# Near scores of the next attention step moved from the head of that step to a place behind its far scores

**Profiler page.** How to read it: one execution, slowest core, us unless ns; L and a number is a source line. 1 busy time by engine, 2 the same in 40 slices (tenths; PEclk the granted TensorE clock), 3 DMA queues, 4 the chain that set the end, 5 groups by cost and what they waited for, 6 DMA issues and landing times.

```text
span 541.9 us, 14978 instructions; the slowest of 8 cores (531.2 to 541.9 us)
## 1 busy us (share of the span) xinstructions
PE 434.6 (80%) x5446; PEld 338.5 (62%) x5446; DVE 336.9 (62%) x760; ACT 306.6 (57%) x736; POOL 273.0 (50%) x426
## 2 busy tenths in 40 slices
PE   0967369948298988998899997899989988898764
PEld 0524269615166766877777776777777866776543
DVE  7768075478166667477665765667657576485416
ACT  1355043445165676577666675677667667586722
POOL 6000001654757575556646666465666655388801
PEclk9966567865577897899999999999999999898958
DMA  7378968289765765978686878775848747464872
GB/s 219 137 203 272 294 166 213 62 225 168 221 190 159 210 164 162 284 220 202 175 220 196 199 200 259 227 233 143 262 152 238 234 115 231 114 209 121 58 91 88
DMA packets 111338, 102.09 MB, mean 188 GB/s; under 512 B 7226, under 2 KB 96458, under 8 KB 111133
## 3 DMA queue, kind: packets, MB, share of 16 engines
q1 hardware_dynamic: 109731, 97.99, 65.1%
q0 software_dynamic: 1536, 3.15, 4.8%
HBM read 53.39 MB, written 48.78 MB: 189 GB/s over the span
## 4 chain that ended last, share of the span: by engine, by line
PE 51%; DMA 12%; DVE 10%; issue 7%; POOL 7%; ACT 5%; SPq 5%; DVEq 2%; POOLq 1%; ACTq 0%
PE po L714 10%; PE lg L665 7%; PE tpy L689 6%; PE aux L761 6%; PE aux L753 6%; DMA prow<-prob 5%; PE tpx L675 4%; POOL spread L1190 3%; DMA spread<-eout,row_from 2%; PE lg L779 2%; PE aux L739 2%; DMA skew<-tlin 2%; PE tpy L675 2%; DMA opnd_k<-klo 2%; POOL bandu L1112 2%
## 5 line engine op out<-in xcount | busy, mean ns | idle before, releaser
L1112 POOL TENSOR_TENSOR bandu<-fold,consts 128x256 f32<-128x256 f32 x128 | 99.0, 778 | 96.6 <-DVE nmax L1479 93.7
L1035 ACT ACTIVATE probT<-tpx 128x512 f32<-128x512 f32 x128 | 76.9, 601 | 70.1 <-PE tpx L675 54.6
L1479 DVE CUSTOM_DVE_ANT_0 lg<-lg,bandu,least 128x512 f32<-128x512 f32 x128 | 97.1, 759 | 26.5 <-DVE least L1465 14.8
L1200 DVE SCALAR_TENSOR_TENSOR tlin<-consts,pk 128x128 f32<-128x128 f32 x116 | 40.1, 351 | 106.1 <-PE pk L636 104.5
L1465 DVE TENSOR_REDUCE least<-lg 128x1 f32<-128x512 f32 x128 | 87.5, 684 | 11.9 <-PE lg L665 11.8
L1051 ACT ACTIVATE prob<-lg,nmax 128x256 f32<-128x256 f32 x128 | 62.7, 490 | 25.8 <-DVE nmax L1479 25.4
L689 PE MATMUL tpy<-consts,prob 128*128 128x128 f32 x256 | 58.7, 314 | 19.3 <-ACT probT L1046 19.2
L714 PE MATMUL po<-probT,vals 128*18 128x128 f32 x2048 | 71.4, 282 | 3.2 <-DMA vals<-vals_d 3.2
L714 PEld LDWEIGHTS po<-probT,vals 128*18 128x18 f32 x2048 | 52.2, 100 | 14.1 <-issue 6.6
L1045 ACT ACTIVATE probT<-tpy 128x256 f32<-128x256 f32 x128 | 49.7, 388 | 18.3 <-PE tpy L675 13.4
L665 PE MATMUL lg<-keys,qa_even 96*128 96x128 bf16 (+7 forms) x232 | 53.1, 318 | 8.1 <-DVE least L1465 6.2
(11 more groups left out here) (218 smaller groups left out, 839.4 us busy)
## 6 DMA issues: line engine op xcount, KB each, us to landing
skew<-tlin SPq DMA_DIRECT2D x32, 512.0 KB, 5.1
prow<-prob SPq DMA_DIRECT2D x96, 128.0 KB, 3.7
fq<-skew SPq DMA_DIRECT2D x16, 512.0 KB, 5.4
near<-prow SPq DMA_DIRECT2D x64, 128.0 KB, 3.2
wi<-in_wi SPq DMA_DIRECT2D x16, 512.0 KB, 6.0
xn<-in_wo SPq DMA_DIRECT2D x16, 512.0 KB, 6.1
keys_x<-opnd_x SPq DMA_DIRECT2D x12, 288.0 KB, 5.3
prow<-prob SPq DMA_DIRECT2D x32, 96.0 KB, 3.2
```

Of the source, the lines that this page charges most:

```text
L1035: a.activation(places(NT // 2, NT), tpx[:], ACT.Exp, scale=-1.0).then_inc(tpx_read, 1)
L1112: p.tensor_tensor(bandu[:, n % NF, 0:WIN].rearrange("p (a c) -> p a c", a=2), fold[:, hd, t].rearrange("p (a c) -> p a c", a=1).to_broadca ...
L1479: v.tensor_tensor_reduce(yb, yb, bandu[:, n % NF], 1.0, found, ALU.add, ALU.min, accum_out=nmax[:, n % NM:n % NM + 1]).then_inc(max_ready, 1)
```

**Starting point.**

- median of 3 runs: 543.44 us (539.48 to 545.16)
- profiled execution: 543.7 us, span of the slowest core 541.9 us
- granted TensorE clock, mean of each core: 0.865 to 0.905
- TensorE, VectorE, ScalarE, GpSimd busy on the slowest core: 80%, 62%, 57%, 50%
- chain that ended last: TensorE 51%, DMA 12%, VectorE 10%, GpSimd 7%
- VectorE idle ahead of the `tlin` read (L1200): 106.1 us, of it 104.5 behind `pk` (L636)
- TensorE's scores (L665) that waited for the far minimum (L1465): 6.5 us in 6 waits, the longest 4.6
- stages, TensorE busy and granted clock: 128 to 200 us: 56.68 of 72 us, 0.75
- 200 to 300 us: 90.63 of 100 us, 0.95
- 300 to 420 us: 108.92 of 120 us, 0.99

**Task.**

```python
xn = _layernorm(x, axis=-1)                       # x: (8, 1024, 256), 16 heads of 16
x = x + _L0_attn_ref(xn, Wq, Wk, Wv, Eq, Ek, Ev) + _L0_ffn_ref(xn, w_router, wi, wo)

# attention with relative positions, clipped at 64
rel = jnp.clip(r[:, None] - r[None, :], -64, 64) + 64
content = jnp.einsum('bhld,bhmd->bhlm', q, k)
rel_k = jnp.einsum('bhld,lmd->bhlm', q, Ek[rel])
rel_q = jnp.einsum('bhmd,lmd->bhlm', k, Eq[rel])
pos_pos = jnp.einsum('lmd,lmd->lm', Eq[rel], Ek[rel])
attn = jax.nn.softmax((content + rel_k + rel_q + pos_pos) / 4.0, axis=-1)
out = einsum('bhlm,bhmd->bhld', attn, v) + einsum('bhlm,lmd->bhld', attn, Ev[rel])

# feed-forward: 8 experts, 2 chosen per token, 128 rows each
expert_in = jnp.einsum('gth,gtec->gech', xg, dispatch)
h = jax.nn.gelu(jnp.einsum('gech,ehf->gecf', expert_in, wi))
expert_out = jnp.einsum('gecf,efh->gech', h, wo)
out = jnp.einsum('gech,gtec->gth', expert_out, combine)
```

**Change tried.** In TensorE's program the call `scores(n, 0)`, which makes the near half of step n at the head of pass n, is taken away; `scores(n + 1, 0)` now stands in pass n directly behind `scores(n + 1, 1)`, ahead of the work in the shared bank and of `ql_later`. Step 0 is made ahead of the loop. The matmuls, the banks and the semaphores waited for are the same.

```diff
                 pe.wait_ge(fold_act, NCH // 2)
                 scores(0, 1)
+                scores(0, 0)
                 for n in range(END + 1):
-                    if n < STEPS:
-                        scores(n, 0)
                     if n == LT:
 
                         pe.wait_ge(q_proj, 2)
@@ -867,6 +866,7 @@
                         near_probs(n - LT)
                     if n + 1 < STEPS:
                         scores(n + 1, 1)
+                        scores(n + 1, 0)
                     shared_bank(n)
                     value_tiles(n)
                     if n < 2:
```

**Forecast.** TensorE's program order was taken to set most of the span. Thirteen heads at 0.6 to 0.8 us of added wait gave 8 to 10 us, less perhaps 3 us: 549 us expected, range 542 to 555.

**After the run.** Run time went up by 3.4%.

| | before | after |
|---|---|---|
| median | 543.44 us (539.48 to 551.54, 5 runs) | 558.38 us (556.53 to 563.65, 5 runs) |
| ratio after to before, 95% interval | | 1.0339 (1.029 to 1.0388) |
| profiled execution, slowest core | 543.7 us, span 541.9 | 563.7 us, span 561.9 |
| median span of the eight cores in that execution | 538.5 us | 551.2 us |

The change made the kernel 3.4% slower.

A forecast was written before the change was run, and what follows sets the result against it.

The forecast's parts named there:

- The bank, and the add once a head: Near scores of n+1 wait for the far minimum behind VectorE's skewed add: 0.6 to 0.8 us in thirteen heads, 8 to 10 us.
- In most steps the minimum is over by 0.5 us or more: VectorE's far minimum ends that far ahead of the near scores' new request for its bank, except once a head.
- the sum: TensorE's added waits for the far minimum, 13 x 0.6 to 0.8 us or 8 to 10 us, less perhaps 3 us.
- The 3 us that ScalarE's waits and the slower clock were to take off: Nearby TensorE waits on ScalarE and the slower clock of the first third take perhaps 3 us off the added waits.
- The tail: Chain of GpSimd gathers behind the last expert result, claimed to stay as it was.
- The other side: First steps: VectorE's 2.17 us stand for near scores comes earlier, TensorE's add pauses are absorbed; about 541 us, no separate chance.

**Why the prediction had the direction right and the size wrong.**

The forecast was 549 us, 5.6 over the kernel before; the changed kernel took 558.4 us. The main cause first. The near scores of a step overwrite the bank whose far minimum VectorE must have read. Moved directly behind the far scores, they ask for that bank before the work in the shared bank (often an expert product of about 2 us) and the small product `pk`, which had covered VectorE's lag; and `pk`, now behind them, starts VectorE's next round later. TensorE, which sets the time of most of the span, now waits for VectorE in two places. Over steps 36 to 104 on core 0 its waits for the far minimum went from 0.3 to 8.2 us and those for the normalisation from 4.5 to 9.1 us. With VectorE's add cut to an eighth the changed kernel took 548.1 us in place of 558.4; with the normalisation ahead of the minimum 551.9 us; with both 537.5 us, against 543.1 us for the kernel before beside it. With `pk` put ahead of the near scores it took 538.2 us, and with the near scores put behind the work in the shared bank, where the wait for the minimum falls to 0.8 us and that for the normalisation stays at 8.8 us, 550.1 us.

- *The bank, and the add once a head.* The prediction said that the near scores would wait once a head, behind the add of 1.22 us, for 0.6 to 0.8 us in thirteen heads, and for the longer time where an expert product had hidden the minimum. The place and the cause held; that the total came out near the forecast is in part luck. On core 0 the passes behind the add (n = 5 mod 8) waited 8.2 us in ten heads, 0.8 us each on average, where before they waited 1.2 us in all. The wait was 0.54 to 0.64 us in the six heads in which the add was short (1.22 us in nearly all), with or without an expert product behind, and 1.04 to 1.37 us in the four in which it took 1.72 to 2.05 us. So fewer heads waited than forecast, and four of them longer, through long adds that the prediction did not have. The cut of the add in both versions puts it at 2.2 points in the changed kernel and 0.6 in the kernel before, a difference of about 1.6 points or some 9 us, with 8 to 10 us forecast; each of the two has an interval of some 0.5 points either way.
- *"In most steps the minimum is over by 0.5 us or more": nearly.* Eight passes with little slack (n = 2 and 6 mod 8) waited 0.16 to 0.43 us, 1.8 us in all.
- *The step that failed: the sum had one wait of TensorE on VectorE and missed the other.* The prediction looked only at what the near scores wait for, not at what they had covered at their old place. At the head of a pass they stood between the product that feeds the normalisation and the matmuls that need its bank back. Once they were gone from there, TensorE waited 0.3 us in most quads of four steps, and in the others, which had waited before, mostly some 0.2 us longer than before: 24 waits and 12.3 us over the run, without the last one at its end, where there had been 10 and 6.7 us. With the normalisation ahead of the minimum the ratio fell by 1.8 points. Not all of that need be the cost of this step: the edit takes the wait below that of the kernel before (2.3 us against 4.5 over steps 36 to 104), and it was not run there.
- *The 3 us that ScalarE's waits and the slower clock were to take off: a second term that failed.* The waits on ScalarE over steps 36 to 104 didn't shrink (11.7 and 11.6 us), and the clock took more instead of giving back. On core 0 TensorE was busy for 203.4 us of these steps where it had been 197.1, at a granted clock of 0.97 in place of 0.99. Two of its stretches at the lower of the two levels (1.2 and 2.4 GHz) begin behind the two longest waits for the minimum: after the wait of 1.37 us that ended at 256.99 us the expert product took 3.00 us, and after that of 1.36 us, 3.41 us, where such a product otherwise takes about 2.0 us. With both edits of VectorE's program the granted clock over these steps was 1.00 on all cores. That the waits bring the lower clock was not tested by itself.
- *Ahead of step 36 no cost shows, but the comparison is loose.* The far minimum of step 36 began at 224.6 us before and 224.2 us after (median of the cores), though on core 0 the waits for the minimum up to there had grown from 6.2 to 10.5 us. From 100 to 200 us core 0 was granted 0.72 of the full clock before and 0.86 after. This difference can't be put down to the change: cores 2 and 3 of the same execution before had 0.83 and 0.80, and they began that step at 223.4 and 221.7 us. With `pk` put ahead of the near scores it began at 218.0 us (median), so a cost ahead of step 36 is not excluded.
- *The tail: unchanged, as forecast.* From the far minimum of step 112, which stands behind the last expert product, to the end of the span it took 74.2 us before and 74.7 us after (medians of the cores).
- *The other side, earlier near scores for VectorE:* its waits for them did go (7.9 us in 3 before on core 0), but its wait for `pk`, which follows in VectorE's order, grew from 104.5 to 113.9 us.

The windows of core 0 from 100 to 200 us (stretch, its length, busy time of TensorE, its weight loads, VectorE, ScalarE and GpSimd, granted clock, DMA share, GB/s), before and then after:

```profile
100.00:200.00 100.00, 76.00 (x823) 54.31 (x821) 60.50 (x145) 52.72 (x131) 61.47 (x96) 0.72 0.74 185
```

```profile
100.00:200.00 100.00, 70.92 (x836) 52.03 (x834) 61.48 (x149) 54.40 (x135) 64.18 (x97) 0.86 0.72 188
```

The long wait of the changed kernel ahead of a slower expert product, and the window behind it:

```profile
256.99 0.40 PE L665 MATMUL lg<-keys,qa_odd 96*128 96x128 bf16 x3 [1.37 <-DVE least L1465]
257.23 3.00 PE L761 MATMUL aux<-xn,hid 128*128 128x128 f32 x16
```

```profile
258.00:261.40 3.40, 3.40 (x32) 2.94 (x31) 0.95 (x2) 1.29 (x3) 0.73 (x1) 0.50 0.26 81
```

The Trainium skill, in Perfetto Trace Analysis, section Matmuls, says that independent groups of matmuls should rotate through different PSUM banks so that the evacuation of one overlaps the matmuls of the next. The trace agrees, with one thing added: here rotation over three banks hid VectorE's read only while other work stood between two groups or VectorE was early. With the covering work the wait for the minimum was 0.3 us over 68 steps, without it 8.2 us, and without it but with `pk` made ahead of the near scores 3.1 us.

What isn't settled: steps 36 to 104 lost 15.6 us on core 0. The two waits make 12.5 us and the longer busy time 6.3 us, while other pauses shrank by about 3 us; how much of the busy time is the lower clock was not worked out row by row. Why two cores of the profiled execution lost some 6 us more between steps 12 and 20 was not found.

**What to carry to other kernels.**

When an instruction moves in the program of the engine that sets the time, make two lists: what it waits for at its new place, and which waits it had been covering at its old one. Both are read from the timeline as slack between the releasing engine's end and the waiting engine's start, and each matters in every pass where that slack is below the length of the moved work. If an earlier producer is wanted, first see in which order its consumer works: here the small product `pk` was what VectorE waited for, and with it placed ahead of the early near scores the kernel took 538.2 us (0.992 of the time before).

**What the runs showed of the hardware.**

VectorE's add of two SBUF operands (128x1024 f32) took 1.22 us in most heads, but 1.71 to 2.16 us in four heads before and in six after (core 0). The add of 1.22 us at 307.13 us of the kernel before had no operation of GpSimd beside it. At 391.92 us of the changed kernel it took 2.04 us while GpSimd multiplied on SBUF operands for the whole of that time, and GpSimd's own operation took 1.71 us in place of 0.73. The Trainium skill says in GPSIMD Engine Reference, section Specifications, that GpSimd shares its SBUF interfaces with VectorE, with contention where a VectorE instruction has two SBUF inputs. These rows agree, and both sides were slowed. In the kernel before, the long adds cost TensorE one wait of 0.38 us; in the changed kernel four of the six are the heads with the longest waits (1.04 to 1.37 us), and the other two, in steps 108 and 116, are followed by no wait for the minimum.
